# Tokenizer of a vision tower: key and value products on four 64x64 quarters of TensorE, values two pairs behind keys, shares spread by DMA

### What is the reference?

```python
x = x.reshape(b, c, h, s, w, s)                       # s = 4, h = w = 16
reduce_feats = x.mean((3, 5)).reshape(b, c, hw).transpose(0, 2, 1)
unf = x.transpose(0, 1, 2, 4, 3, 5).reshape(b, c, hw, n).transpose(0, 2, 3, 1)   # n = 16 pixels
q  = _ln(reduce_feats, ln_q_w, ln_q_b) @ Wq.T         # one query per patch, 8 heads of 8
kv = _ln(unf, ln_kv_w, ln_kv_b) @ Wkv.T               # a key and a value per pixel
attn  = softmax(einsum('bhpd,bhpnd->bhpn', q * scale, k), axis=-1)
aggre = einsum('bhpn,bhpnd->bhpd', attn, v)
return reduce_feats + aggre @ proj_w.T + proj_b
```

### What was edited?

- The 64x64 blocks are multiplied one by one: a chunk's keys use the blocks on the diagonal (image 0 on rows and columns 0 to 63, image 1 on 64 to 127), its values the two others (image 0's values come out on partitions 64 to 127, image 1's on 0 to 63). Eight quarter matmuls for each piece of 256 pixels are issued in the order key 0, key 1, value 0, value 1.
- A step does the values of pair n, the last chunk of keys of pair n+1 and the first seven of pair n+2, and the statistics and query of pair n+3.
- The shares stay float32 in one product; eight DMAs a pair copy each of 16 rows to 8 partitions, 2 KB each, straight into `tok_wide`. The three parts, the spreading matmuls and ScalarE's copies are gone.
- The images are loaded in halves, and the pooling, squares and means go by halves.
- The query's last two matmuls and its normalization move to the end of the step.

```diff
+def crossed(m):          # the 64x64 blocks off the diagonal
...
-    w.add("tok_wp", twice(np.asarray(x["L0_tok_proj_w"]).T))
+    w.add("tok_wp", crossed(np.asarray(x["L0_tok_proj_w"]).T))
...
-LAG = 5
+AHEAD = 3
+SHIFT = 1
...
+        def keyed(n, s, j):
+            return (n + 2, (s + 2) % NX, j - SHIFT) if j >= SHIFT else (n + 1, (s + 1) % NX, NCH + j - SHIFT)
...                                                        # sync
+        def spread_shares(m, c):
+            row = 32 * (c % NG) + 16 * (c // NG)
+            sp.wait_ge(S["zmul"], past(m * NCH - NCH + c + 1))
+            sp.dma_start(wide[:, c * CH:(c + 1) * CH],
+                         share[row:row + 16, :].unsqueeze(1).broadcast_to([16, HD, CH])).then_inc(wide_in[c], 16)
...                                                        # tensor
-            mm(ps[:, WIDE[c % 2], :], spread[0:R, (c // NG) * P:(c // NG + 1) * P], stack[0:R, at:at + CH]).then_inc(S["wide_mm"], 1)
...
+        def quarter_mm(bank, w, slot, c, k, img, crossed):
+            n = STRIDE * IMG
+            at = slot * PIX + c * CH + k * n
+            lo = 64 * img
+            o = 64 - lo if crossed else lo
+            v = xt[lo:lo + 64, at:at + n].rearrange("p (i w j) -> p w i j", i=STRIDE, w=SIDE, j=STRIDE)
+            return mm(ps[o:o + 64, bank, k * n:(k + 1) * n], w[lo:lo + 64, lo:lo + 64], v)
+
+        def keys_and_values(n, s, j):
+            m, ms, c = keyed(n, s, j)
+            has_key, has_value = there(m), there(n)
+            if has_key:
+                pe.wait_ge(S["kq"], past(m * NCH + c - 1))
+            if has_value:
+                pe.wait_ge(S["zmul"], past(n * NCH + j - 1)).then_inc(S["free"], 1)
+            for k in range(CH // (STRIDE * IMG)):
+                if has_key:
+                    for img in range(2):
+                        last = quarter_mm(KEY[c % 2], wkc, ms, c, k, img, False)
+                    if k:
+                        last.then_inc(S["kx"], 1)
+                if has_value:
+                    for img in range(2):
+                        last = quarter_mm(VALUE[j % 2], wvc, s, j, k, img, True)
+                    if k:
+                        last.then_inc(S["vx"], 1)
+
+        def step(n, i, s):
+            a, sa = n + AHEAD, (s + AHEAD) % NX
...
+            for j in range(NCH):
+                keys_and_values(n, s, j)
+                if j == 0 and there(a):
+                    mean_mm(a, sa, 0, loads)
+                if j == SHIFT and there(n + 1):
+                    score_mm(n + 1, 1)
+                if j == 2:
+                    if there(n - 1):
                         project(n - 1)
+                    if there(a):
+                        var_mm(a, 0)
+                if j == 3 and there(a):
+                    mean_mm(a, sa, 1, loads)
+                if j == 5:
+                    if there(n + 2):
+                        score_mm(n + 2, 0)
...
+                        mm(ps[:, QUERY, 0:TOK], K("centre"), pooled[:, sa * TOK:(sa + 1) * TOK]).then_inc(S["qc"], 1)
+                if j == 6 and there(a):
+                    pe.wait_ge(S["qsq"], a + 1)
+                    mm(ps[:, QUERY, TOK:2 * TOK], K("mean"), qsq[:, :]).then_inc(S["qv"], 1)
+                    var_mm(a, 1)
+                if j == 7 and there(a):
+                    pe.wait_ge(S["qa"], a + 1)
+                    mm(ps[:, QUERY, TOK:2 * TOK], W("tok_wq"), qa[:, :]).then_inc(S["qq"], 1)
...                                                        # scalar
-            A(wide[:, (c % 3) * CH:(c % 3 + 1) * CH], ps[:, WIDE[c % 2], :], ACT.Copy).then_inc(S["wide"], 1)
...                                                        # vector
-                V.tensor_tensor(patches(part[0][:, :]), patches(attn[:, :]), over_pixels(rden[:, :], CP), ALU.mult).then_inc(S["hi"], 1)
-                dve.wait_ge(S["hi"], m + 1)
-                V.tensor_tensor(patches(attn[:, :]), patches(attn[:, :]), over_pixels(rden[:, :], CP), ALU.mult).then_inc(S["attn"], 1)
...
+            V.tensor_tensor(patches(share[:, :]), patches(attn[:, :]), over_pixels(rden[:, :], CP), ALU.mult).then_inc(S["share"], 1)
...
+        def step(n, i, s):
+            a, sa = n + AHEAD, (s + AHEAD) % NX
+            for j in range(NCH):
+                m, ms, c = keyed(n, s, j)
+                if there(m):
+                    key(m, ms, c)
+                if there(n):
+                    value(n, j)
+                    if j:
+                        reduce(n, j - 1)
+                if j == 1 and there(n + 1):
+                    normed_scores(n + 1, (s + 1) % NX)
+                if j == 2:
+                    if there(n + 1):
+                        shifted(n + 1)
+                    if there(n - 1):
+                        token(n - 1, i, s - 1)
+                if j == 4 and there(n + 1):
+                    denominator(n + 1)
+                    shares(n + 1)
+            if there(n):
+                reduce(n, NCH - 1)
+            if there(a):
+                query_norm(a)
+                variance(a, sa)
```

More of the change, by code:

```diff
@@ L60, in twice @@
     return out
+def crossed(m):
+    m = np.asarray(m, np.float32)
+    out = np.zeros((2 * m.shape[0], 2 * m.shape[1]), np.float32)
+    out[: m.shape[0], m.shape[1]:] = m
+    out[m.shape[0]:, : m.shape[1]] = m
+    return out
 def column(v):
@@ L199, in tokenizer @@
     NG = 4
+    HALF = PIX // 2
     def sb(name, cols, dt=F32):
@@ L207, in tokenizer @@
     xt = sb("tok_x", NX * PIX)
-    sq = sb("tok_sq", NCH * CH)
+    sq = sb("tok_sq", 4 * CH)
     kq = sb("tok_kq", NCH * CH)
[L210 to L213, removed]
+    half = sb("tok_half", HALF // 2)
+    quarter = sb("tok_quarter", HALF // 4)
+    eighth = half[:, 0:HALF // 8]
+    pooled = sb("tok_pooled", NX * TOK)
     base = sb("tok_base", 2 * TOK)
-    qsq, qr, qn, qa = (kq[:, CH + k * TOK:CH + (k + 1) * TOK] for k in range(4))
+    qsq = sb("tok_qsq", TOK)
+    qr = sb("tok_qr", TOK)
+    qa, qn = qsq, qr
     qs = sb("tok_qs", 2 * TOK)
@@ L224, in tokenizer @@
     rden = sb("tok_rden", CP)
[L225 to L228, removed]
+    share = sb("tok_share", CH)
+    wide = sb("tok_wide", NCH * CH)
     zp = sb("tok_zp", 3 * CH)
@@ L237, in tokenizer @@
     ps = psum
[L238 to L244, removed]
+    KEY, VALUE = (2, 3), (0, 1)
+    VAR, SCORE, QUERY, MEAN = 4, 5, 6, 7
+    PROJ = QUERY
+    x_in = [[sem(f"x_in{s}{h}") for h in "ab"] for s in range(NX)]
+    wide_in = [sem(f"wide_in{c}") for c in range(NCH)]
     names = ("prep_dve prep_pe prep_act prep2_pe prep2_act half quarter eighth pooled sq mean mean2 varq low0 var rstd qc qsq qv qr qn qa qq qs base "
-             "kx kq scored s1 top shifted exp den rden er attn hi rest mid lo wide_mm wide vx zmul zred pj tok")
+             "kx kq scored s1 top shifted exp den rden er share vx zmul zred pj tok free")
     S = Sems(nc, ctx, "tok", names)
@@ L250, in mm @@
         return nc.tensor.matmul(out, lhsT, rhs, start=start, stop=stop, **kw)
[L252 to L259, removed]
     def by_patch(v, k):
@@ L270, in over_pixels, with there @@
         return v.unsqueeze(2).broadcast_to([P, n, PX])
+    def there(pair):
+        return not isinstance(pair, int) or 0 <= pair < NP
     def steps(eng, step):
-        for s in range(NX):
-            step(0, s, NX)
+        for n in range(-AHEAD, NX):
+            step(n, n // NX, n % NX)
         with eng.Fori(1, NP // NX - 1) as i:
             for s in range(NX):
-                step(i, s, NX)
-        for s in range(NX):
-            step(NP // NX - 1, s, NX - 1 - s)
+                step(i * NX + s, i, s)
+        for n in range(NP - NX, NP):
+            step(n, n // NX, n % NX)
+    def keyed(n, s, j):
+        return (n + 2, (s + 2) % NX, j - SHIFT) if j >= SHIFT else (n + 1, (s + 1) % NX, NCH + j - SHIFT)
     block = ctx.enter_context(nc.Block())
@@ L300, in reload @@
[L300 to L319, removed]
+        def load(s, h, pair):
+            at = s * PIX + h * HALF
+            sp.dma_start(xt[:, at:at + HALF], x[pair][:, h * HALF:(h + 1) * HALF]).then_inc(x_in[s][h], 16)
+        def spread_shares(m, c):
[3 more added lines that the diff above has]
+                         share[row:row + 16, :].unsqueeze(1).broadcast_to([16, HD, CH])).then_inc(wide_in[c], 16)
@@ new lines, in _ @@
+        for s in range(NX):
+            for h in range(2):
+                load(s, h, s)
+        def step(n, i, s):
+            more = there(n) and (not isinstance(n, int) or n + NX < NP)
+            if more:
+                sp.wait_ge(S["vx"], n * NCH + 4)
+                load(s, 0, i * NX + (NX + s))
+            if there(n + 1):
+                sp.wait_ge(S["share"], n + 2)
+                for c in range(NCH):
+                    spread_shares(n + 1, c)
+            if more:
+                sp.wait_ge(S["vx"], n * NCH + NCH)
+                load(s, 1, i * NX + (NX + s))
@@ L321, in _ @@
+        steps(sp, step)
     @block.gpsimd
     def _(pool):
```

(220 more changed lines are left out.)

173 lines of the change are left out of this document (16 added, 157 removed).

### What did one profiled run look like?

The page is one execution under the profiler, slowest core; times in us unless marked ns, Lnnn a source line. Parts: engine busy times, 40 slices in busy tenths (PEclk is TensorE's granted clock), DMA queues, the critical chain, the costliest instruction groups (busy, mean ns, idle before and its releaser), DMA issues. The chain is left out here.

```text
span 2562.2 us, 35059 instructions
## 1 busy us (share of the span) xinstructions
PE 2247.9 (88%) x10812; PEld 1177.0 (46%) x10812; DVE 1845.4 (72%) x3883; ACT 1542.2 (60%) x2746; POOL 456.1 (18%) x311
## 2 busy tenths in 40 slices
PE   6999999999999688888777678778779999999997
PEld 3555555555555455566444445555422222222222
DVE  3888888888888555555799765665667777777775
ACT  4666666666665477777677656656535555555553
POOL 4453535454544000000000011101000000000000
PEclk9999999999999799989899979988779999999999
DMA  4232323232221000000000100000000000000000
GB/s 185 79 113 83 108 87 104 91 100 94 96 98 52 7 1 1 0 0 0 1 1 0 25 1 1 0 0 0 0 1 5 5 8 6 6 8 4 8 5 13
DMA packets 44946, 89.33 MB, mean 35 GB/s; under 512 B 26192, under 2 KB 40528, under 8 KB 40528
## 3 DMA queue, kind: packets, MB, share of 16 engines
q1 hardware_dynamic: 44880, 88.52, 10.3%
HBM read 71.71 MB, written 4.19 MB: 30 GB/s over the span
## 5 line engine op out<-in xcount | busy, mean ns | idle before, releaser
L1900 DVE SCALAR_TENSOR_TENSOR mo_hid<-psum,mo_nb,mo_gbs 128x1024 f32<-128x1024 f32 x256 | 328.1, 1282 | 142.2 <-ACT mo_gbs L1760 90.0
L1760 ACT ACTIVATE mo_gbs<-psum 128x1024 f32<-128x1024 f32 x256 | 261.4, 1021 | 223.8 <-PE psum L1656 223.8
L1672 PE MATMUL psum<-mo_hid,mo_w2c 128*64 128x512 f32 x1024 | 276.8, 619 | 5.9 <-DVE mo_hid L1900 5.3
L548 ACT ACTIVATE tok_wide<-psum 128x512 f32<-128x512 f32 x256 | 152.7, 597 | 211.4 <-PE psum L250 208.1
L250 PE MATMUL psum<-tok_x,tok_wkc 128*128 128x256 f32 x1024 | 263.1, 392 | 17.9 <-ACT tok_qs L569 17.1
L250 PE MATMUL psum<-tok_x,tok_wvc 128*128 128x256 f32 x1024 | 265.2, 381 | 0.6 <-DVE tok_zp L634 0.6
L634 DVE TENSOR_TENSOR tok_zp<-psum,tok_wide 128x512 f32<-128x512 f32 x256 | 175.4, 685 | 118.0 <-PE psum L250 117.4
L250 PEld LDWEIGHTS psum<-tok_x,tok_wkc 128*128 128x128 f32 x1024 | 181.4, 189 | 85.1 <-ACT tok_qs L569 30.0
L250 PEld LDWEIGHTS psum<-tok_x,tok_wvc 128*128 128x128 f32 x1024 | 196.5, 192 | 39.0 <-DVE tok_zp L634 2.1
L1403 POOL TENSOR_TENSOR ho_mr<-ho_vps,ho_tab 128x256 f32<-128x256 f32 x32 | 23.3, 728 | 940.8 <-ACT ho_vps L1352 940.7
L621 DVE TENSOR_TENSOR tok_kq<-psum,tok_qs 128x512 f32<-128x512 f32 x256 | 173.4, 687 | 21.3 <-PE psum L250 15.6
(11 more groups left out here) (311 smaller groups left out, 4633.5 us busy)
## 6 DMA issues: line engine op xcount, KB each, us to landing
tok_x<-x SPq DMA_DIRECT2D x32, 2048.0 KB, 7.6
tok_stack<-tok_part SPq DMA_DIRECT2D x384, 32.0 KB, 1.9
out<-mo_yb SPq DMA_DIRECT2D x64, 64.0 KB, 1.6
weights_sb<-weights_in SPq DMA_DIRECT2D x1, 1789.0 KB, 9.3
consts_sb<-consts SPq DMA_DIRECT2D x1, 1170.0 KB, 5.3
mo_stage<-experts_up SPq DMA_DIRECT2D x2, 512.0 KB, 6.4
mo_wdown<-experts_down SPq DMA_DIRECT2D x1, 512.0 KB, 8.9
```

The lines of the kernel that those rows point to most:

```text
L548: A(wide[:, (c % 3) * CH:(c % 3 + 1) * CH], ps[:, WIDE[c % 2], :], ACT.Copy).then_inc(S["wide"], 1)
L1672: m = mm(ps[64 * img:64 * img + 64, Y, :], w2c[:, C * e:C * e + C], hid[e % 2][:, UT * img:UT * img + UT], start=False, stop=(e == NE - 1))
L1760: A(images(gbs[e % 2]), ps[:, GB:GB + 2, :], ACT.Copy).then_inc(S["gbs"], 1)
L1900: V.scalar_tensor_tensor(images(hid[e % 2]), ps[:, at:at + 2, :], nb1[:, e:e + 1], images(gbs[e % 2]), ALU.max, ALU.mult)\
```

### How fast was the old version?

| | before |
|---|---|
| median of 3 runs | 2560.88 us |
| the profiled execution, its own time | 2563.97 us |
| its span in the trace | 2562.2 us |
| mean granted TensorE clock | 0.948 |
| TensorE busy | 2247.9 us (88%) |
| VectorE busy | 1845.4 us (72%) |
| ScalarE busy | 1542.2 us (60%) |
| GpSimd busy | 456.1 us (18%) |
| DMA | 89.33 MB, mean 35 GB/s |

### What happened to the run time?

The kernel now needs 9.1% more time.

The kernel with the change takes 2794.42 us (median, 2794.02 to 2796.3), against 2561.88 us of before in the same runs: 1.0905 times, 95% interval 1.0886 to 1.0924. It is slower by 232 us.

What follows compares the result with a forecast made beforehand. TensorE bound the tokenizer before; the change leaves it 18 us a pair and VectorE the bound at 20.0. With gaps of 1.7 and 0.8, 22.5 instead of 25.3: 87 us less, 7 more for filling, so 2480 us, between 2425 and 2550.

Steps and rivals of the forecast that it cites:

- That fits: DMAs in the tokenizer: 2 MB of shares beside 2 MB of pixels per pair fit, at today's share of 0.29.
- The quarters side by side: Tokenizer, TensorE: four quarters run at once, a chunk's keys and values share 0.86 us; eight chunks give back 8.6 us.
- share product: Tokenizer, VectorE: it loses one product, counted at 0.68 us, and becomes the bound at 20.0 us a pair.
- strongest counter-case of the forecast: Quarters writing one PSUM bank run only two at a time: some 27 us a pair, near 2615 us; chance of slower 0.12.
- 22.5 us a pair, with VectorE as the bound: Tokenizer: VectorE's 20.0 us plus gaps of about 1.7 and perhaps 0.8 make 22.5 us a pair instead of 25.3.
- the filling: Start of the tokenizer: about 7 us more to fill a pipeline one pair deeper.
- the gap at the end of the step: VectorE waits while query normalization, ScalarE's 0.61 us and the query matmul precede the next keys: about 1.7 us a pair.
- the uneven work after it: Early in the tokenizer's step: uneven TensorE work costs perhaps 0.8 us more a pair.

### Why was the prediction wrong?

The forecast was 2480 us, faster by 82; measured were 2794.42, slower by 232.

**The main cause.** The load of the second half of each pair's pixels stands on SyncE's queue behind eight share copies that hold the queue for 14.7 us. Pixels landed, shares computed (9.1 us), copies issued (14.9), next pixels loaded (9.9) is a closed ring of 33.4 to 33.9 us, where a pair took 25.3. Moving the load ahead of six of the eight copies, and nothing else, brought 2794.42 to 2584.12 us; making the copies fast by reading 128 rows instead of 16, and nothing else (it gives the values wrong shares), brought 2602.92.

**"That fits" was the step that failed.** The forecast judged 2 MB of share copies a pair by the DMA share of the pixels and parts (0.29 of 25.3 us) and found room. It erred twice. Bytes were taken to cost the same wherever they are read: while the eight copies ran, the traffic was 89 to 107 GB/s in 12 of 18 slices of the trace, and with all 128 rows as source 376 to 387. In the DMA engines' time a pair took 22 us instead of the 7.3 of before; with the 128 rows, for the same bytes, 11.7 (a share of 0.43 of 27.3 us). And room on the engines was taken as enough, without walking SyncE's list in order, where the load follows the copies. Neither would have closed the ring alone. With the load ahead, the query normalized earlier and the copies as slow as before, all of it did fit: 2487.01 us, 22.9 us a pair from 200 to 700 us, a DMA share of 0.88.

On the first point, the Trainium skill, "SBUF — State Buffer", "Door 1: The DMA port swizzle", says that DMA bandwidth depends on how many of the memory's 16 ports the partitions reach, and gives the rule by which partitions map to ports. By it 16 neighbouring rows reach 4 of the 16 ports, which of the page's 435 GB/s would leave 109, an estimate from that page; the trace's 89 to 107 GB/s agree with it. The other six slices, 127 to 221 GB/s, are above it; copies of different rows are in flight together there, and towards the end pixels, but which of them makes it was not looked into. The run with the other source changed the form of the transfer as well as the rows, so the ports as the mechanism are argued; shown is that what the copies read, and in which form, is the cause.

**The quarters side by side: right.** Two key and two value quarters started every 0.22 us, and a chunk's keys and values streamed in 0.87 us, the forecast's 0.86. But TensorE no longer bound: with whole matmuls put back the kernel took 2788.36 us, the same within its runs. (In that run the share product was 1.0 us a pair shorter, so how much the quarters gave inside the ring stays open.) The strongest counter-case of the forecast, that quarters on different rows could not write one PSUM bank together, did not occur. The Trainium skill, "TensorEngine Tiling (Array Packing)", "Gotcha 1: PSUM Pressure", states that different row tiles cannot access the same bank simultaneously. Here they wrote one bank at once, on different partitions, at full pace; the measurement decides.

**22.5 us a pair, with VectorE as the bound: right in size, for a kernel that this was not.** With the pixel load moved forward and the query normalized one chunk earlier the kernel took 2487.01 us, 22.2 us a pair. VectorE was busy 86% there and the DMA engines 88%, so that VectorE was the bound is likely and not shown. That 2487 lies so near the forecast's 2480 is in part luck: the 0.3 us a pair below the forecast gave 10 us, and the filling (first token at 96.1 us instead of 81.4, where 7 us were forecast) and the stages behind the tokenizer took 8 and 5 back. As the change has it, the gap at the end of the step was mis-sized. The forecast had 1.7 us for it and 0.8 us for the uneven work after it. With the ring open by faster copies, VectorE stood 3.19 us there and then 1.32 and 1.43 us, 5.9 together: TensorE had stood 4.5 us for the query, and its first matmuls after that ran at a granted clock of 0.50 (a chunk in 1.75 us instead of 0.87), for which the forecast had no term. Moving the normalization alone, with the load already forward, gave back 97 us (2584.12 to 2487.01). That is why opening the ring alone did not make the kernel faster than before, 2584.12 and 2602.92 against 2562 to 2565: with the load moved a pair took 25.4 us from first to last token, as before the change (25.3), and the first token came 18 us later.

**The share product: missed.** It was counted at 0.68 us. In the changed kernel it took 1.74, as GpSimd's pooling ran beside it; in the runs where the pooling did not, 0.69 to 0.70.

**The filling: 7 us forecast, 18 measured** (first token at 99.5 us instead of 81.4).

### What carries over to other kernels?

Before bytes are moved to the DMA engines, look at which partitions they are read from and written to, and walk the issuing queue's list in order: a load that is needed soon must not stand behind transfers that are needed late, however much room the engines have. Then look for a closed ring: if the late work can start only when the load has landed, the two latencies add up in every turn. Ask too whether the late work needs that load at all, or waits for it only because another engine's list has the two in that order. And when TensorE gets faster, a wait that one engine's list puts at a step's end can cost twice: here 4.5 us cost the wait and then a clock of 0.50, while after 1.14 us the next quarters still started every 0.22 us.

### What did the runs show of the hardware?

- Where a copy reads: 256 KB from 16 rows, each written to 8 partitions, held the queue for 1.83 us in the mean of eight; 256 KB from 128 rows, 0.63 us; 32 KB from 16 rows to 16, 0.64 us (5.09 to 5.19 us for eight). The first two of the eight copies from 16 rows took 1.21 us together, as little as two of the others: the queue was held longer only once several were in flight. The whole kernel took the same time with the copies from 128 rows (2602.92 us) and with those of 32 KB (2603.14).
- The clock after a wait: while TensorE stood 4.5 us for the query its granted clock fell from 1.00 to 0.50, the 1.2 GHz level. In the 2.8 us of work right behind the wait it was 0.50, with a pitch of 0.42 us for four quarters, against 0.22 us at 1.00. After the 7.6 us wait for pixels in the changed kernel the clock was 0.66 in the mean from 409 to 418.2 us.
- VectorE's product of two tensors in SBUF and GpSimd: 682 to 696 ns where the pooling (GpSimd, two SBUF inputs, 2.35 us) was not under way when it began, 1744 to 1985 ns in the mean where it was. GpSimd's operation, begun first, kept its 2.35 us; where it began 0.05 us after VectorE's product, it took 2.88 and VectorE's 0.69 (the kernel with the load alone moved). A product of VectorE with one input in PSUM took 0.68 us beside the same pooling.
- Four 64x64 float32 quarters ran side by side at the pace of one, with two of them writing different partitions of the same PSUM bank.
